# Output projection behind the states in seven pairs of eight, with two moves in the orders of ScalarE and VectorE

### Which function is being tuned?

```python
def _fastmax_causal_p1(q, k, v):
    qn = jnp.max(jnp.linalg.norm(q, axis=-1), axis=-1)[..., None, None]
    kn = jnp.max(jnp.linalg.norm(k, axis=-1), axis=-1)[..., None, None]
    q = LIM * q / qn
    k = LIM * k / kn
    kv = jnp.cumsum(k[..., :, None] * v[..., None, :], axis=2)
    num = A0 * jnp.cumsum(v, axis=2) + A1 * jnp.einsum('bhnd,bhnde->bhne', q, kv)
    ksum = jnp.cumsum(k, axis=2)
    den = A0 * jnp.arange(1, n + 1) + A1 * jnp.einsum('bhnd,bhnd->bhn', q, ksum)
    return num / den[..., None]
...
xn = _layernorm(x, axis=-1)
s = attention(xn) @ Wo.T + bo
g = _silu(feed_forward(xn))
x = x + s * g
```

### Which lines change?

TensorE: from t = 1 on, `project_out(u - 3)` stands behind `states` and ahead of `spread_norms`; at t = 0 it stays where it was. The wait for k's squares now stands ahead of the norms in the body, and inside `norms` only for the first two pairs. ScalarE: the copy of the second head's weights goes from the end of the turn before to behind `scale_q`, and so behind the squares. GpSimd: at t = 0 two small pieces of work go between the two heads' `split_weights`. VectorE: the second head's weights are made behind `split_k`, which then stands between the two heads.

```diff
 # GpSimd
                     split_weights(u, 0)
-                    split_weights(u, 1)
                     if t == 0 and not last:
                         ln_rstd_of(b + 1)
                     if t == 0 and not first:
                         scale_gate(b - 1)
+                    split_weights(u, 1)
 # TensorE
             def norms(n):
+                if n < 2:
+                    pe.wait_ge(k_sq_ready, n + 1)
                 pe.wait_ge(q_sq_ready, n + 1)
-                pe.wait_ge(k_sq_ready, n + 1)
...
-                    if first and t == 3:
-                        pe.wait_ge(wo_hi_ready, 1)
-                        pe.wait_ge(wo_lo_ready, 1)
-                    if not (first and t < 3):
+                    if t == 0 and not first:
                         project_out(u - 3)
+                    if more:
+                        pe.wait_ge(k_sq_ready, n + 1)
...
                     states(u, half, pair, NP * b + (4 if t < 4 else 8))
+                    if first and t == 3:
+                        pe.wait_ge(wo_hi_ready, 1)
+                        pe.wait_ge(wo_lo_ready, 1)
+                    if t and not (first and t < 3):
+                        project_out(u - 3)
                     if more:
                         spread_norms(n)
 # ScalarE
             copy_weights(0, 0)
-            copy_weights(0, 1)
...
                     if more:
                         scale_q(n)
+                    copy_weights(u, 1)
...
                     if u + 1 < PAIRS:
                         copy_weights(u + 1, 0)
-                        copy_weights(u + 1, 1)
 # VectorE
                     if u + 1 < PAIRS:
                         make_weights(u + 1, 0)
-                        make_weights(u + 1, 1)
...
                     if more:
                         split_k(n)
+                    if u + 1 < PAIRS:
+                        make_weights(u + 1, 1)
```

### Where does the old version spend its time?

The page is one execution under the profiler, slowest core; times in us unless marked ns, Lnnn a source line. Parts: engine busy times, 40 slices in busy tenths (PEclk is TensorE's granted clock), DMA queues, the critical chain, the costliest instruction groups (busy, mean ns, idle before and its releaser), DMA issues.

```text
span 988.5 us, 38487 instructions
## 1 busy us (share of the span) xinstructions
PE 935.3 (95%) x15063; PEld 585.0 (59%) x15063; DVE 828.3 (84%) x1949; ACT 698.0 (71%) x1348; POOL 630.7 (64%) x668
## 2 busy tenths in 40 slices
PE   4699999999999999999999999999999999999995
PEld 1356566566666666565665665666665666656663
DVE  6788988888888888888888898888888888898773
ACT  5577777767767677777767777777776777776772
POOL 6466756657666666766666576665766665675664
PEclk9999999999999999999999999999999999999998
DMA  4133353543535344452534434344353544434433
GB/s 141 21 64 78 69 109 64 85 86 69 106 62 106 68 84 85 74 104 60 98 78 74 98 63 108 65 85 89 71 97 68 105 69 83 88 70 93 65 80 65
DMA packets 288820, 80.20 MB, mean 81 GB/s; under 512 B 262016, under 2 KB 288256, under 8 KB 288640
## 3 DMA queue, kind: packets, MB, share of 16 engines
q1 hardware_dynamic: 288640, 77.73, 41.5%
HBM read 11.08 MB, written 4.19 MB: 15 GB/s over the span
## 4 chain that ended last, share of the span: by engine, by line
PE 55%; issue 14%; DVE 14%; POOL 13%; ACT 2%; DMA 1%; POOLq 0%; DVEq 0%; ACTq 0%
PE b_o L693 7%; POOL w_lo L457 7%; PE b_s L667 6%; PE b_n L636 5%; DVE b_n L1185 4%; PE b_s L584 4%; PE b_s L586 4%; PE b_s L585 4%; PE b_n L642 3%; DVE xn L1140 2%; PE b_o L686 2%; PE b_y L584 2%; POOL hid_lo L468 2%; PE b_y L586 2%; PE b_y L585 2%
## 5 line engine op out<-in xcount | busy, mean ns | idle before, releaser
L457 POOL TENSOR_TENSOR w_lo<-weights,w_hi 128x512 f16<-128x512 f32 x256 | 291.5, 1160 | 15.5 <-ACT w_hi L953 15.5
L450 POOL TENSOR_TENSOR norm_inv<-norm_prod,minus_half 128x1 f32<-128x1 f32 x128 | 69.2, 541 | 304.4 <-DVE norm_prod L1197 300.1
L1168 DVE SCALAR_TENSOR_TENSOR weights<-b_s,causal 128x512 f32<-128x512 f32 x256 | 164.6, 684 | 0.5 <-PE b_s L667 0.4
L940 ACT ACTIVATE k_hi<-b_k,norm_inv 128x512 f16<-128x512 f32 x127 | 87.2, 687 | 109.7 <-POOL norm_inv L450 109.7
L953 ACT ACTIVATE w_hi<-weights 128x512 f16<-128x512 f32 x256 | 149.1, 620 | 3.7 <-DVE weights L1168 1.7
L463 POOL TENSOR_TENSOR o_lo<-o,o_hi 128x512 f16<-128x512 f32 x127 | 147.2, 1159 | 0.7 <-ACT o_hi L966 0.7
L1185 DVE TENSOR_REDUCE b_n<-b_n 128x1 f32<-128x256 f32 x128 | 55.0, 430 | 97.7 <-PE b_n L636 97.7
L959 ACT ACTIVATE state_hi<-b_o 128x198 f16<-128x198 f32 x128 | 42.9, 335 | 129.7 <-PE b_o L652 129.7
L693 PE MATMUL b_o<-v_hi,w_hi 128*128 128x66 f16 x1024 | 113.3, 194 | 0.0
L693 PE MATMUL b_o<-v_lo,w_hi 128*128 128x66 f16 x1024 | 112.3, 193 | 0.0
L693 PE MATMUL b_o<-v_hi,w_lo 128*128 128x66 f16 x1024 | 111.5, 193 | 0.0
(11 more groups left out here) (255 smaller groups left out, 2964.1 us busy)
## 6 DMA issues: line engine op xcount, KB each, us to landing
x_in<-X SPq DMA_DIRECT2D x16, 256.0 KB, 3.3
x_res<-X SPq DMA_DIRECT2D x16, 256.0 KB, 3.3
out<-out_sb SPq DMA_DIRECT2D x16, 256.0 KB, 2.6
k_tok<-k_hi SPq DMA_TRANSPOSE x128, 2.4
k_tok<-k_lo SPq DMA_TRANSPOSE x128, 2.6
oT_hi<-o_hi SPq DMA_TRANSPOSE x127, 3.2
oT_lo<-o_lo SPq DMA_TRANSPOSE x127, 2.4
wv<-WvT SPq DMA_DIRECT2D x1, 512.0 KB, 3.9
```

The source lines that it names most:

```text
L457: pool.tensor_tensor(w_lo[:, h], weights[:, h], w_hi[:, h], ALU.subtract).then_inc(w_lo_ready[h], 1)
L940: act.activation(k_hi[:, n % 2], k_bank(n), ACT.Copy, scale=norm_inv[:, 0:1]).then_inc(k_hi_ready, 1)
L1168: dve.scalar_tensor_tensor(out=weights[:, h], in0=b_s_both[:, h].rearrange("p (c q) -> p c q", c=C), scalar=W_SCALE, in1=causal_all, op0=A ...
```

### How fast was the old version?

| | us |
|---|---|
| time, median of 3 runs (990.35 to 992.27) | 991.52 |
| time of the profiled execution | 990.34 |
| span of the profiled execution | 988.5 |
| PE busy | 935.3 (95%) |
| DVE busy | 828.3 (84%) |
| ACT busy | 698.0 (71%) |
| POOL busy | 630.7 (64%) |

### Faster or slower?

Slower: a run takes 0.55% more time than it did.

| | before | after |
|---|---|---|
| time, median, us | 991.52 | 997.48 (995.08 to 998.14) |
| ratio to before, 95% interval | | 1.0055 (1.0039 to 1.0071) |
| profiled execution: span, us | 988.5 | 995.8 |
| PE busy, us | 935.3 | 930.0 |
| DVE busy, us | 828.3 | 819.0 |

The kernel became slower: by 6.0 us between the medians, and by 0.55% in the ratio over all runs. The busy times of TensorE and VectorE do not show it, for both fell a little. What grew is waiting. These are the groups of waits of the kernel after, from 200 to 800 us: total us, times, longest us. The last two answer to the earlier trace rows.

What follows compares the result with a forecast made beforehand. It took TensorE as nearly always at work, VectorE with little more air. Losing 0.6 to 0.7 us in two pairs plus some tenths, against 1.0 us won, nets 0.3 us per batch, 16 x 0.3 = 5 us: 996 us, range 978 to 1010.

Steps and rivals of the forecast that it cites:

- the two opposite halves: Per batch of eight pairs: 1.0 us won on TensorE against VectorE's losses in two pairs and the tight ones.
- TensorE's gain: Spreading product behind the output projection: 0.24 us less per pair, 0.1 us back, about 0.14 us left in seven of eight.
- the 0.24 us wait for the reduced norms: TensorE's stop per pair ahead of the small spreading product, 19.5 us over 81 pairs; claimed to vanish behind the projection.
- VectorE's wait for k_hi: VectorE with k_lo next stands still from 443.02 to 443.71, 0.7 us in each pair.
- the moved 0.65 us: Second head's weights on VectorE, half of 1.29 us, claimed to go into the idle time ahead of the norm reduction.
- the old wait ahead of the reduction: VectorE's idle time before its norm reduction: 0.6 to 1 us in most pairs, 2.3 us in one, nothing in two.
- some tenths lost in the tight ones: Pairs with tight VectorE idle time ahead of the reduction: some tenths of a us lost.
- The layer norm turn, t = 1: Reduction at 404.45, no wait before it: norm chain pushed 0.5 to 0.7 us, about half hidden by slack behind the projection.
- The turn t = 0: Reduction at 397.28, no wait before it: VectorE's moved weights push the norm chain 0.5 to 0.7 us, about half hidden.
- The sum: Losses in two pairs and the tight ones against 1.0 us won: net loss about 0.3 us per batch of eight pairs.

### Why the prediction came out right, and which step of it missed

The main cause, outright: the change is two halves of opposite sign. TensorE's new order alone takes 18.5 us off (972.51 against 991.02 us). The later weights of the second head, on VectorE, ScalarE and GpSimd, put 25.0 us on (997.48 against 972.51 us), and the loss lies in two of the eight turns of each batch, t = 0 and t = 1. With the second head's weights made and copied early again for these two turns alone, and GpSimd's old order at t = 0 with them, the kernel took 970.44 us. The forecast was 996 us, slower by 0.45%; the time was 997.48 us, slower by 0.55% in the ratio over all runs. The direction and the two opposite halves were right. The sizes of both and the mechanism of one of the two turns were not, as the rest of this section tells; the closeness of the number is in part luck.

TensorE's gain. The prediction took away the 0.24 us wait for the reduced norms and gave 0.1 us back for k's squares, 0.14 us in seven turns, 16 us in all, and named 976 us as the time if only this acted. TensorE's part alone took 972.51 us. The mechanism was right. Its spread was not even: from one k_lo to the next, 0.27 us in the turn of the down product, 0.07 to 0.21 us in the five after t = 1, and nothing at t = 1. The 0.17 us at t = 0 are a shift of k_lo: from one inverse of the norms to the next that turn took 6.99 us, and 6.97 us in the kernel before. So t = 0, where the projection does not move, and t = 1, where VectorE went from k_lo to the reduction without a wait, gained nothing.

VectorE's wait for k_hi. The prediction put it at 0.7 us in each turn. With TensorE's old order and the rest of the change it was 0.69 us in all turns but t = 0. In the changed kernel it was 0.33 us in most, for VectorE reaches the scores before TensorE has finished them (a new wait of 0.35 us there, 20.1 us over 61 times), so the same idle time is in two places. It was right that this time costs nothing where the moved 0.65 us fits into the old wait ahead of the reduction: these turns gained 0.15 to 0.36 us each. It was wrong to expect some tenths lost in the tight ones among them.

The layer norm turn, t = 1. The prediction had the norm chain pushed by 0.5 to 0.7 us, half of it hidden behind the moved projection. The reduction came 0.99 us later behind k_lo, and the turn grew by 0.99 us. The term was too small for two reasons. Nothing was hidden: TensorE stood idle 0.92 us behind the projection. And the layer norm itself took 0.41 us longer, beside a piece of GpSimd's that had moved. With the second head's weights made early for this turn alone, the layer norm took 1.55 us instead of 1.97 us, the turn 6.85 us instead of 7.84 us, and the kernel 985.52 us.

The turn t = 0. This is the step that failed: the prediction had VectorE's moved weights delay the norm chain here too, in its words "the reductions at 397.28 and 404.45 follow the work before them without a wait ... There it pushes the norm chain by 0.5 to 0.7 us each". At t = 0 the end of VectorE's part of the chain was not pushed at all; the product of the norms ended 5.60 us behind k_lo before and after. The moved weights cost it 0.6 us, but a small layer norm instruction ahead of the reduction, which had taken 0.73 us, now took 0.15 us. What grew the turn by 0.98 us was GpSimd: the second head's lo part, 1.16 us, moved from a stretch where GpSimd had time into one where it also has the root of the layer norm and the gate, and the inverse of the norms waited behind all three. The prediction read only VectorE and ScalarE at this point. With GpSimd's old order alone put back the kernel took 1001.59 us, 4 us more, so GpSimd's own reordering helped and the late weights are to blame.

The sum. The losing turns cost 1.97 us per batch and the winning turns gave 1.48 us where 1.0 us stood, so the net was 0.49 us per batch against 0.3 us: two misses offset each other. The prediction's own working does not reach its 0.3 us either. A push of 0.5 to 0.7 us with half of it hidden leaves 0.25 to 0.35 us in each of the two turns, 0.5 to 0.7 us for both. A net loss of 0.3 us needs 0.6 to 0.7 us in each, or as much again in the tight turns, which lost nothing. This too is why the near number is in part luck.

Not settled: why the two halves together cost 13 us less than their sum. One part is shown. With the later weights and TensorE's old order, the output projection at t = 3 waits up to 0.5 us for VectorE to read the old sum, and that turn is 0.60 us longer, some 8 us over 14 batches; the changed kernel has no such wait. The other 5 us were not followed.

### What carries over to other kernels?

When a piece of work is moved within a fixed order, look at every engine that handles its result, turn by turn: a place that has air in six turns can be full in two, and here those two cost more than the six won (1.97 against 1.48 us per batch). The turns with extra work (a layer norm, a gate) can keep their own order; with two turns excepted the same change gave 970.44 us instead of 997.48 us. A turn's length depends on the mark that it is measured by, so it is worth taking a second mark before a gain is put down to one turn. Splitting a change by engine before judging it shows such opposite halves: 972.51 us with TensorE's order alone, 1029.34 us with all but TensorE's.

A share of busy time is a poor guide to what is left. TensorE was busy 95% of the span before, and its new order alone, with the same work, took 1.9% off the time. The Trainium skill, Trainium Kernel Development and Optimization, Performance Expectations, warns that the busy time of matmuls is a bad metric for how close a kernel is to roofline, the limit of the chip; the runs agree: TensorE's busy time fell from 935.3 to 930.0 us while the time rose.

### What did the runs show of the hardware?

Some instructions of VectorE take longer while GpSimd works, and the wait stands inside their own busy time. One of the four layer norm instructions at t = 1 took 1202 ns where their median is 345 ns. This is the kernel after, the instructions that write `xn` from 407 to 410 us (durations least, median, greatest in ns):

```profile
L1144 DVE TENSOR_SCALAR xn<-x_in,ln_mean,ln_rstd x4: 340/345/1202, 407.2 to 408.0; 128x128 f32<-128x128 f32 x4
```

And GpSimd in the same stretch:

```profile
407.94 1.16 POOL L457 TENSOR_TENSOR w_lo<-weights,w_hi 128x512 f16<-128x512 f32 x1 [1.71 <-ACT w_hi L958]
```

GpSimd starts at 407.94 and ends at 409.10, and the long instruction, begun at 408.0, ends just behind it. In the kernel before, the greatest of the four was 789 ns, beside a GpSimd piece that ended at 403.68 us.

```profile
L1140 DVE TENSOR_SCALAR xn<-x_in,ln_mean,ln_rstd x4: 333/335/789, 403.0 to 404.2; 128x128 f32<-128x128 f32 x4
```

The difference of the two, 0.41 us, is all that the layer norm grew by. With VectorE's old order put back in the changed kernel, GpSimd stood idle during these four, and the greatest took 346 ns. The small instruction at t = 0 is the same case the other way: in VectorE's timeline before it stood beside a GpSimd piece that ended at 396.72 us,

```profile
396.01 0.73 DVE L1116 TENSOR_TENSOR ln_gap<-ln_stats 128x4 f32<-128x4 f32 x1
```

and after, with GpSimd idle, it took 0.15 us:

```profile
399.27 0.15 DVE L1120 TENSOR_TENSOR ln_gap<-ln_stats 128x4 f32<-128x4 f32 x1
```

The Trainium skill, SBUF — State Buffer, Who interferes with whom, says that the two engines share one pair of ports to the memory, held for a whole instruction, so that the one which comes second stands still; it counts among the takers VectorE's instructions with two inputs in that memory and its faster `tensor_scalar` forms. The traces agree: GpSimd had begun first each time, and the instructions took 1202 against 345 ns, and 0.73 against 0.15 us. The product of the norms at t = 0, which ends just behind GpSimd's gate with 0.54 and 0.46 us instead of 0.22 us, fits this too. Not every instruction is held: in the kernel before, `o`, which reads `b_o` in PSUM, TensorE's result memory, took its usual 0.69 us at 401.75 us beside the same piece of GpSimd's. A long `busy` of a short VectorE instruction is therefore a reason to look at GpSimd's row at that time, and an order that moves GpSimd's work also moves this cost.
